# VectorE multiplies all four first tiles by gamma, identity products regrouped, two weight loads issued later

### Which function is being tuned?

```python
def attn(x, gamma, wq, wk, wv, wa, wg, wo):
    x = rmsnorm(x, gamma)                  # over the last axis, times sqrt(D)
    q = x @ wq; k = x @ wk; v = x @ wv
    a = sigmoid(x @ wa); g = x @ wg
    y = gated_scan(a, k * v) * q           # y_t = a_t * y_(t-1) + k_t v_t
    return (y * silu(g)) @ wo

def ffn(x, W_r, W_k, W_v, mu_r, mu_k):     # x_prev is x shifted by one token
    xr = mu_r * x + (1 - mu_r) * x_prev
    xk = mu_k * x + (1 - mu_k) * x_prev
    return sigmoid(xr @ W_r.T) * (relu(xk @ W_k.T) ** 2 @ W_v.T)

x = x + attn(layernorm(x), ...)            # x: 8 x 2048 x 1024
x = x + ffn(layernorm(x), ...)
```

### What was edited?

`first_tile`, in which ScalarE multiplied tile 0 of block 0 by gamma in eight pieces, is gone; VectorE does that tile in one operation, between the third and the fourth statistic. Of the four weight loads that GpSimd issued between root 0 and root 1 (v, a, q, g of chunk 0), two stay and two come behind root 2. The comments MATS order is k, v, a, q, g, so the loads kept are v and a. There are 105 identity products ahead of the first turn (85 before), and 20 and 8 behind the first and second turn (45 and 12 before).

```diff
--- before.py
+++ after.py
@@ -233,10 +233,10 @@
 
         def first_unit():
 
-            idle_products(45)
+            idle_products(20)
             columns(0, 0, 0, 0, 128)
             turn(0, 1)
-            idle_products(12)
+            idle_products(8)
             columns(0, 0, 1, 0, 128)
             idle_products(8)
             turn(0, 2)
@@ -322,7 +322,7 @@
                         tokens_times(name, b, 2 * t + h, src, w, h * 512, (h + 1) * 512)
 
         pe.wait_ge(ident_p, 2)
-        idle_products(85)
+        idle_products(105)
         turn(0, 0)
         for b, c in UNITS:
             if (b, c) == (0, 0):
@@ -353,7 +353,7 @@
             ve.bn_aggr(mv[w][:, t, :], bst[w][:, t, :]).then_inc(agg[w], 1)
 
         def turned_tile(b, t):
-            if (b, t) == (0, 1):
+            if (b, t) == (0, 0):
                 ve.wait_ge(gam_in, 16)
             wait_full(ve, "t", b, t)
             ve.tensor_tensor(
@@ -424,8 +424,10 @@
             ve.tensor_tensor(rs[:, i % 4, :], bank("w", b, i)[:, :], rs[:, i % 4, :], OP.mult).then_inc(free_of("w", b, i), 1)
 
         ve.memset(xh2T[:, :, PAD - 1:PAD], 0.0).then_inc(ready_v, 1)
-        for t in range(NT):
+        for t in range(3):
             statistics(1, 0, t, xin)
+        turned_tile(0, 0)
+        statistics(1, 0, 3, xin)
         for t in range(1, NT):
             turned_tile(0, t)
         ve.wait_ge(mu_in, 16)
@@ -480,16 +482,6 @@
                 dst[:, n % 2, :], src[:, t, :], AF.Identity, bias=nmr[w][:, t:t + 1],
                 scale=rstd[w][:, t:t + 1]).then_inc(applied[w], 1)
 
-        def first_tile():
-
-            ac.wait_ge(gam_in, 16)
-            wait_full(ac, "t", 0, 0)
-            for kc in range(NCH):
-                ins = ac.activation(
-                    xhatT[:, 0, kc, :128], bank("t", 0, 0)[:, :].bitcast(BF16)[:, kc * 128:(kc + 1) * 128],
-                    AF.Copy, scale=gam[:, kc:kc + 1])
-            ins.then_inc(free_of("t", 0, 0), 1)
-
         def times_gamma(b):
             for s in range(2):
                 ac.wait_ge(turned[1][s], 16 * 2 * (b - 1))
@@ -534,9 +526,7 @@
         ac.dma_start(gam[:, :], gam_d[:, :]).then_inc(gam_in, 16)
         ac.dma_start(mu[:, :], mu_d[:, :]).then_inc(mu_in, 16)
         ac.preload_act_table_set("sigmoid_and_others")
-        apply(1, 0, 0, xin, xn)
-        first_tile()
-        for t in range(1, NT):
+        for t in range(NT):
             apply(1, 0, t, xin, xn)
         j = 0
         for b, c in UNITS:
@@ -612,10 +602,12 @@
         po.wait_ge(xin_in[0], 16)
         load_weights(0, 0)
         root(1, 0, 0)
-        for m in range(1, 5):
-            load_weights(0, m)
+        load_weights(0, 1)
+        load_weights(0, 2)
         root(1, 0, 1)
         root(1, 0, 2)
+        load_weights(0, 3)
+        load_weights(0, 4)
         root(1, 0, 3)
         for c in range(1, FIRST):
             for m in range(5):
```

### Where does the old version spend its time?

The page is one execution under the profiler, slowest core; times in us unless marked ns, Lnnn a source line. Parts: engine busy times, 40 slices in busy tenths (PEclk is TensorE's granted clock), DMA queues, the critical chain, the costliest instruction groups (busy, mean ns, idle before and its releaser), DMA issues.

```text
span 522.5 us, 8141 instructions; the slowest of 8 cores (519.7 to 522.5 us)
## 1 busy us (share of the span) xinstructions
PE 510.1 (98%) x2584; PEld 247.0 (47%) x2630; DVE 268.1 (51%) x365; ACT 182.7 (35%) x281; POOL 194.4 (37%) x293
## 2 busy tenths in 40 slices
PE   6999899999999999999999999999999999999997
PEld 6844474444444444444444444444444444444443
DVE  3534754554436445674365767668644733641023
ACT  2422512231214614332513424263614624722310
POOL 3931431445232221331212434383245434435431
PEclk9999999999999999999999999999999999999999
DMA  7999525566874664461408479777335035021012
GB/s 184 149 166 228 103 61 100 122 97 144 158 130 97 183 180 121 122 185 57 162 40 203 60 119 204 127 150 168 60 145 179 2 121 186 16 82 80 2 71 92
DMA packets 46698, 63.46 MB, mean 121 GB/s; under 512 B 27968, under 2 KB 28224, under 8 KB 46656
## 3 DMA queue, kind: packets, MB, share of 16 engines
q1 hardware_dynamic: 36000, 44.05, 27.5%
q0 software_dynamic: 10368, 18.88, 23.9%
q10 hardware_dynamic: 288, 0.01, 0.0%
HBM read 60.83 MB, written 14.68 MB: 145 GB/s over the span
## 4 chain that ended last, share of the span: by engine, by line
PE 84%; DMA 7%; POOL 3%; issue 2%; DVE 1%; ACT 1%; SPq 0%; DVEq 0%; POOLq 0%; ACTq 0%
PE pp L228 44%; PE pp L301 21%; PE pp L291 11%; PE pp L277 8%; DMA wA<-w_attn 4%; DMA xin<-x 3%; POOL wA L595 1%; ACT xhatT L498 1%; DMA xhatT<-xn 1%; DVE bst L351 1%; POOL rstd L588 1%; POOL vt L586 0%; POOL nmr L590 0%; ACT xn L479 0%; DVE xhatT L359 0%
## 5 line engine op out<-in xcount | busy, mean ns | idle before, releaser
L228 PE MATMUL pp<-xhatT,wA 128*128 128x512 bf16 (+2 forms) x1360 | 277.1, 363 | 3.0 <-DVE xhatT L359 1.6
L228 PEld LDWEIGHTS pp<-xhatT,wA 128*128 128x128 bf16 x1384 | 131.9, 98 | 146.0 <-issue 2.3
L634 POOL TENSOR_TENSOR y<-kk,sg 128x512 bf16<-128x512 f32 x32 | 42.8, 1338 | 98.9 <-DVE kk L393 98.9
L301 PE MATMUL pp<-wF_v,ksq 128*128 128x512 bf16 (+1 forms) x261 | 57.7, 372 | 0.2
L301 PE MATMUL pp<-wF_r,xr 128*128 128x512 bf16 x249 | 57.5, 379 | 0.4
L291 PE MATMUL pp<-xk,wF_k 128*128 128x512 bf16 x251 | 55.6, 379 | 0.3
L277 PE MATMUL pp<-wo,y 128*128 128x512 bf16 x249 | 55.4, 379 | 0.4
L424 DVE TENSOR_TENSOR rs<-pp,rs 128x512 f32<-128x512 f32 x30 | 20.5, 690 | 68.4 <-PE pp L301 68.4
L373 DVE TENSOR_TENSOR kk<-pp,kk 128x512 f32<-128x512 f32 x32 | 22.1, 689 | 56.2 <-ACT kk L505 28.7
L664 POOL TENSOR_TENSOR xf<-xf,rs 128x512 f32<-128x512 f32 x24 | 31.4, 1311 | 50.9 <-DVE rs L424 50.9
L385 DVE TENSOR_TENSOR_SCAN ss<-aa,carry,kk 128x512 f32<-128x512 f32 x24 | 30.8, 1284 | 29.0 <-ACT aa L512 26.8
(11 more groups left out here) (40 smaller groups left out, 349.6 us busy)
## 6 DMA issues: line engine op xcount, KB each, us to landing
wA<-w_attn POOLq DMA_DIRECT2D x40, 256.0 KB, 8.0
xin<-x SPq DMA_DIRECT2D x16, 512.0 KB, 5.7
x<-x SPq DMA_DIRECT2D x16, 512.0 KB, 4.4
out<-x SPq DMA_DIRECT2D x15, 512.0 KB, 3.1
xf<-out SPq DMA_DIRECT2D x12, 512.0 KB, 4.5
out<-xf SPq DMA_DIRECT2D x12, 512.0 KB, 2.9
wo<-w_out POOLq DMA_DIRECT2D x8, 256.0 KB, 5.6
wF_k<-w_ffn POOLq DMA_DIRECT2D x8, 256.0 KB, 6.1
```

What stands on the lines that cost most here:

```text
L228: ins = pe.matmul(bank(name, b, c)[:, lo:hi], wA[:, c, m, kc * 128:(kc + 1) * 128], xhatT[:, b % 2, kc, lo:hi], start=(kc == 0), stop=(kc ...
L301: ins = pe.matmul(bank(name, b, i)[:, :hi - lo], src[:, kc, t * 128:(t + 1) * 128], w[:, kc * D + lo: kc * D + hi], start=(kc == 0), stop= ...
L634: po.tensor_tensor(y2[:, y2_slot(b, c), :], kk[:, u % 2, :], sg[:, u % 2, :], OP.mult).then_inc(y2_done, 1)
```

### How long did it take before?

| | |
|---|---|
| time, median of 2 runs | 524.4 us (524.1 to 524.7) |
| the profiled execution, its own time | 524.07 us |
| its span (slowest core, core 4) | 522.5 us |
| span, all cores | 519.7 to 522.5 us |
| TensorE busy | 510.1 us, 98% of the span |
| VectorE, GpSimd, ScalarE busy | 51%, 37%, 35% |
| chain that ended last | PE 84%, DMA 7%, POOL 3%, issue 2% |

### What did the forecast say?

The prediction took weight-load landings, through a load of x to the joining unit, as the bound. Minus 0.8 us in the opening, plus 0.8 at the join and 0 to 0.3 more meant no change: 524.4 us, range 523.3 to 525.5.

### Faster or slower?

Change in run time: +0.20%.

The changed kernel took 524.98 us (median of 30 runs, 524.12 at the fastest) against 524.04 us for the kernel before (median of 29 runs, 523.12 at the fastest): a ratio of 1.0020, 95% interval 1.0014 to 1.0026. That is about 1 us slower, small but clear. Ratios here leave disturbed runs out, medians do not, so the two can differ in the fourth digit.

The account below looks back on a forecast made before the run.

Parts of the forecast that it names:

- TensorE's opening gets 0.5 to 1.0 us shorter: From 20 us on, TensorE was to run 0.5 to 1.0 us earlier; the sum counted minus 0.8 us.
- Tile 0: In the opening, one VectorE product (1.23 us) replacing ScalarE's eight (2.17 us) was to ready this tile perhaps 0.5 us earlier.
- Tile 1: In the opening, moving two of four loads behind root 2 was to get this tile normalised some 1.1 us earlier.
- The join takes that gain back: it waits 2.1 to 2.6 us in place of 1.58 us: At the joining unit, TensorE was to wait longer because the load of x lands when it did; plus 0.8 us.
- The landings stay where they were; at most 0.3 us through root 3: Load landings were set by bytes; VectorE's product would delay root 3 and chunk 1's loads, adding 0 to 0.3 us.
- the strongest way to a slower kernel: Near 16 us, moved loads leave DMA engines without work about 1 us, delaying later landings and join: 525.4 us; no chance given.
- The granted clock stays at 1.00: TensorE's granted clock in the window table was expected to stay at 1.00; no time was attached.

### Why was the prediction wrong?

The prediction was no change, 524.4 us; the kernel lost 0.94 us (ratio 1.0020, interval 1.0014 to 1.0026). The time, 524.98 us, lies in the range of 523.3 to 525.5 us, but the forecast of no change fell.

**The main cause**, shown for about half of the loss, is the place of two weight loads (those of the matrices q and g of chunk 0; v and a are the two ahead of them). Issued behind root 2 instead of ahead of root 1, at 14.2 instead of about 11 us in the slowest core, they reach the DMA engines after v and a have nearly drained. Moved from 10 to 25 us, mean of the cores: 2.40 MB before, 2.25 MB changed. The 0.15 MB missing are 0.9 us (an estimate) at the 166 GB/s at which the queue runs from 28 to 40 us, and VectorE starts the joining unit 0.82 us later in the mean of the cores (60.79 against 59.97 us). Moving these loads alone, in the kernel before, gave 2.23 MB, a mean span 1.0 us longer and a ratio of 1.0011 (1.0002 to 1.0020). Moving them further, behind root 3, emptied the engines of the slowest core for 2.6 us, left 1.87 MB and gave 1.0069 (1.0053 to 1.0084). With them put back in the changed kernel the bytes were 2.38 MB and the ratio 1.0008 (0.9999 to 1.0017). Against this stands one run: with the two loads of the changed kernel between root 1 and root 2 the bytes were back as well (2.36 MB), and the ratio was still 1.0012 (1.0003 to 1.0021).

The mean hides that the cores lose differently. On the four cores whose first tile of x lands before 5 us, q and g were issued at about 8.9 us before and at 13.2 to 13.9 us now; these cores moved 0.21 MB less and begin the join 1.3 us later. On the four late cores the loads went from 10.8 to 11.5 us to 13.9 to 14.2 us; they moved 0.09 MB less and begin it 0.35 us later. The time is that of the slowest core, mostly a late one, which fits that moving the loads alone cost 1.0 us of mean span and only 0.5 us of time.

Step by step:

- *TensorE's opening gets 0.5 to 1.0 us shorter*: right. ScalarE's first copy of `kk` starts 0.96 us earlier in the slowest core (21.66 against 22.62 us). Tile 0 was ready 0.58 us earlier, as forecast (0.5 us), but gave TensorE only 0.11 us, since the first products wait for the weight tile until 14.39 us. Tile 1 gave the rest: ScalarE began to normalise it 1.5 us earlier (12.69 against 14.20 us; forecast 1.1 us), since root 1 ended 1.2 us earlier (12.59 against 13.77 us) and ScalarE no longer stood in its products of tile 0 until 14.36 us.
- *The join takes that gain back: it waits 2.1 to 2.6 us in place of 1.58 us*: right that the gain is lost and that a load of x releases the join, wrong on where. In the slowest core the wait at the join was 1.45 us, no longer than before. TensorE had lost its lead on the way, 0.71 us of it waiting for a weight tile at 54.45 us, and came to the join 0.50 us later than before (62.81 against 62.31 us).
- *The landings stay where they were; at most 0.3 us through root 3*: wrong, and this is the step that failed. Issue by itself went as forecast: the loads of chunk 1 left GpSimd 0.19 us later in the slowest core (16.93 against 16.74 us). But the forecast read the DMA share of 1.07 in the window of 28 to 40 us and applied it to the stretch before 21 us, where the loads were moved. There, from 15 to 18 us, the share fell from 1.05 to 0.84. I had put the gap down as the strongest way to a slower kernel, at about 1 us near 16 us and 525.4 us, and then left it out of the sum: it was a term put at nothing, and it measured 0.82 us at the join in the mean of the cores. What was missing was the time from issue to first byte: with both loads behind root 3 the engines of the slowest core stood still until 2.0 us after the issue (1.2 to 2.5 us over the cores). A load issued at 14.2 us so brings nothing before about 16.2 us, an estimate from that row, and the changed kernel's transfer rate is at its lowest, 16 to 33 GB/s, at 16.8 to 17.1 us.
- *The granted clock stays at 1.00*: wrong on some cores, in the kernel before too. In the changed kernel cores 3 and 5 had 0.63 and 0.59 from 15 to 18 us. These are cores whose first tile of x lands early (about 4.5 us). Core 5 of the changed kernel, TensorE's timeline:

```profile
9.80 1.28 PE L205 MATMUL pp<-ident 128*128 128x128 bf16 x20
14.43 0.61 PE L228 MATMUL pp<-xhatT,wA 128*128 128x128 bf16 x8 [3.35 <-DMA wA<-w_attn]
...
16.82 1.06 PE L205 MATMUL pp<-ident 128*128 128x128 bf16 x8
```

Core 6 of the kernel before, which also had its tile early:

```profile
9.54 2.67 PE L205 MATMUL pp<-ident 128*128 128x128 bf16 x45
13.31 0.61 PE L228 MATMUL pp<-xhatT,wA 128*128 128x128 bf16 x8 [1.09 <-DMA wA<-w_attn]
```

With 45 identity products the gap in front of the weight tile was 1.09 us and the clock stayed at 1.00; with 20 it was 3.35 us and the clock fell. But on core 3 of the kernel before, where x landed last (7.1 us), the 85 identity products ran out 3.36 us ahead of the first turn, and the clock fell to 0.51; its timeline and its window:

```profile
11.72 0.76 PE L211 MATMUL pp<-ident,xn 128*128 128x128 bf16 x8 [3.36 <-ACT xn L479]
12.27 4.20 PE L205 MATMUL pp<-ident 128*128 128x128 bf16 x45
```

```profile
12.00:15.00 3.00, 3.00 (x32) 3.00 (x30) 1.82 (x5) 2.42 (x9) 2.36 (x7) 0.51 0.96 127
```

No core of the changed kernel fell there in its profiled execution (with the loads put back one did, to 0.50): the regrouping, 105 ahead and 20 behind, took idle time from the late cores and gave it to the early ones. In the changed kernel this did not set the end: core 5 starts the join at 62.91 us, the slowest core at 64.26 us. With the loads put back it did, in the profiled execution (join at 63.98 us, the other cores 61.18 to 63.21 us).

What stays open: how the rest of the 0.94 us divides. The loads alone account for 1.0 us of mean span but only about 0.5 us of the slowest core's time. With the loads put back 0.4 us remains, with an interval that includes 1.000, and 0.4 us in the mean span as well. Two things are seen in traces, and that either makes this remainder is argued. One is the clock on early cores; but with the loads put back those of cores 0 to 3 whose clock over the whole span stayed at 0.998 or more were also 0.2 us longer than in the kernel before (520.72 against 520.50 us), so it is not all of it. The other is VectorE's product ahead of the fourth statistic: with the loads put back, the loads of chunk 1 are still issued 0.38 us later in the mean of the cores (16.58 against 16.20 us, profiled executions on two chips), and from 18 to 21 us the engines moved 140 GB/s against 152, which is 0.035 MB or, at 166 GB/s, an estimated 0.2 us. VectorE's product alone and the identity products alone were measured only on a chip whose clock was at 0.96 to 0.99 throughout (ratios 0.9995, interval 0.9873 to 1.0116, and 1.0047, interval 1.0013 to 1.0082), which cannot divide 0.4 us.

The Trainium skill, "DMA: Bandwidth & Descriptors", section "SWDGE vs HWDGE vs iDMA", says that a transfer which casts can only be issued from GpSimd. In this case the casting weight loads are all in GpSimd's queue, in one order with the roots, so that an earlier root is paid with a later load; no run here issued them from elsewhere.

### What carries over to other kernels?

When a load moves behind other work of its issuing engine, look at the DMA share and the bytes in the window where its bytes were due, not where the queue is long. Here the queue was full afterwards, so the gap was not made up, and it came out at the next load that something waited for. Check the path through the transfers as well as the engines' path: here a gain of 0.96 us in TensorE's opening was worth nothing, and 0.15 MB missing by 25 us came with a join 0.82 us later. Look at all cores and not only at the slowest: in this case the same edit cost early cores 1.3 us and late ones 0.35 us, and the same number of fill products left one kind of core idle for longer and the other for less.

### What did the runs show of the hardware?

- From the issue of a weight load on GpSimd to its first bytes passed 2.0 us with the engines empty (issued at 16.79 us, nothing moved until 18.75 us, both loads behind root 3, slowest core); on the eight cores of that execution it was 1.2 to 2.5 us.
- With all eight cores loading weights with the cast, a core moved 160 to 172 GB/s from 28 to 40 us, with the DMA engines busy more than all of the time by the table's count (1.06 to 1.09).
- The granted clock fell from 2.4 towards 1.2 GHz (0.50 to 0.63 as a mean of 3 us) on one or two cores in each of the eight profiled executions, after waits of TensorE of 2.15 to 3.58 us that ended between 11 and 16 us. It stayed at 1.00 on cores whose longest wait there was up to 2.99 us, so the length of the wait alone does not decide. On the core that waited 3.58 us the first eight products of 128 columns still took 0.61 us, eight at 16.41 us took 1.06 us, and eight at 19.86 us 0.61 us again. The Trainium skill, "TensorE: Matmul & The Clock Gate", section "Part 1: The HAM clock gate", says "the default state is throttled, and activity releases the throttle"; these rows agree: the clock fell after idle time and came back while TensorE was busy.
- VectorE's first statistic, which waits for the first tile of x, starts at 4.4 to 4.7 us on some cores and at 6.1 to 7.2 us on others in the same execution, though SyncE issues the load at about 1.07 us, and which cores are early differs from run to run. In each of the eight profiled executions it was exactly one core of each of the pairs 0 and 1, 2 and 3, 4 and 5, 6 and 7.
